# First row tiles as halves, scale-only normalisation, first scales ahead of bias sums, three transfers behind the rows

## The edit

The first normalisation works on five jobs of 2, 2, 4, 4 and 4 tiles instead of four of 4. It multiplies by the scale alone: the mean is not subtracted from the rows, since the qkv weights are now centred by a product on TensorE (`centre-0`), as the other two weights were already. Three of the five normalisations run on ScalarE, two on VectorE; the low part of the qkv weights moves from GpSimd to VectorE. GpSimd makes all first scales before the first bias sum and zeroes `vnext` later. The head masks, the projection weight and the bias are issued from the SyncE queue behind the rows instead of from ScalarE's. The warm-up on TensorE has 8 products instead of 16. The lists of all engines are written anew, also behind the first block, with some squares, copies and one half rotation on other engines than before; only their beginnings are shown.

```diff
-NORM_JOBS = [GROUPS, MLP_JOBS[0], GROUPS, MLP_JOBS[1]]
+NORM_JOBS = [[(0, 2), (2, 2)] + GROUPS[1:], MLP_JOBS[0], GROUPS, MLP_JOBS[1]]
+J0 = len(NORM_JOBS[0])
-WARM_UP = 16
+WARM_UP = 8
     "pe": """
-keep_warm-3 turn-0-0 keep_warm-4 kv-0-0 q-0 turn-0-1 kv-0-1 turn-0-2 kv-1-0 q-1 kv-1-1 kv-2-0 kv-2-1 turn-0-3 q-2
-acc-0 acc-1 kv-3-0 kv-3-1 q-3 acc-2 acc-3 centre-1 ao-0 ao-1 at-0 centre-2 pr-0 at-1 turn-1-0 ao-2 f1-0-0 f1-0-1
+centre-0 turn-0-0 keep_warm-3 turn-0-1 kv-0-0 kv-0-1 turn-0-2 q-0 turn-0-3 kv-1-0 kv-1-1 q-1 kv-2-0 kv-2-1 turn-0-4
+q-2 acc-0 acc-1 kv-3-0 kv-3-1 q-3 acc-2 acc-3 centre-1 ao-0 ao-1 centre-2 at-0 keep_warm-4 pr-0 at-1 turn-1-0 ao-2
...
     "act": """
-w_hi-0 hi-0-0 kv_exp-0-0 hi-0-1 q_exp-0 kv_exp-0-1 hi-0-2 kv_exp-1-0 q_exp-1 kv_exp-1-1 kv_exp-2-0 hi-0-3 q_exp-2
-kv_exp-2-1 kv_exp-3-0 kv_exp-3-1 q_exp-3 w_hi-1 aT_copy-0 w_hi-2 hi-1-0 aT_copy-1 relu-0-0 relu-0-1 hi-1-1 sq-0-0
+norm-0-0 w_hi-0 hi-0-0 norm-0-1 hi-0-1 norm-0-2 kv_exp-0-0 hi-0-2 q_exp-0 hi-0-3 kv_exp-0-1 kv_exp-1-0 q_exp-1
+kv_exp-1-1 hi-0-4 kv_exp-2-0 kv_exp-2-1 q_exp-2 kv_exp-3-0 kv_exp-3-1 q_exp-3 w_hi-1 aT_copy-0 w_hi-2 hi-1-0 aT_copy-1
...
     "dve": """
-stats-0-0 stats-0-1 norm-0-0 stats-0-2 lo-0-0 norm-0-1 stats-0-3 norm-0-2 lo-0-1 k_phi-0-0 k_phi-0-1 lo-0-2 norm-0-3
-k_phi-1-0 q_phi-0 k_phi-1-1 q_phi-1 k_phi-2-0 lo-0-3 q_phi-2 k_phi-2-1 k_phi-3-0 k_phi-3-1 diag q_phi-3 heads-0
+stats-0-0 stats-0-1 stats-0-2 w_lo-0 lo-0-0 stats-0-3 lo-0-1 stats-0-4 k_phi-0-0 norm-0-3 lo-0-2 lo-0-3 k_phi-0-1
+norm-0-4 k_phi-1-0 q_phi-0 k_phi-1-1 lo-0-4 k_phi-2-0 q_phi-1 k_phi-2-1 k_phi-3-0 k_phi-3-1 diag q_phi-2 q_phi-3
...
     "pool": """
-vnext_zero rstd-0-0 centre rstd-0-1 w_lo-0 rstd-0-2 rstd-0-3 ids bias-0 rstd-1-0 sq-0-1 bias-1 bias-2 rstd-1-1
-rstd-1-2 sq-1-3 bias-3 lo-1-3 rstd-1-3 rstd-2-0 rstd-1-4 sq-4-0 sq-4-1 rstd-2-1 row_sum-0 row_sum-1 row_sum-2
+centre rstd-0-0 ids rstd-0-1 rstd-0-2 rstd-0-3 rstd-0-4 bias-0 bias-1 bias-2 rstd-1-0 rstd-1-1 rstd-1-2 lo-1-3 bias-3
+rstd-1-3 vnext_zero rstd-2-0 sq-3-3 rstd-1-4 rstd-2-1 sq-4-3 row_sum-0 row_sum-1 row_sum-2 row_sum-3 lo-2-2 rstd-2-2
...
@@ SyncE
-            for g in range(G):
-                sp.dma_start(xs[:, TG * g:TG * g + TG, :], x_t[:, TG * g:TG * g + TG, :]).then_inc(x_in[g], 16)
+            for j, (t0, nt) in enumerate(NORM_JOBS[0]):
+                sp.dma_start(xs[:, t0:t0 + nt, :], x_t[:, t0:t0 + nt, :]).then_inc(x_in[j], 16)
+            for dst, src in ((heads_sb[:], heads), (wp[:], w_proj), (bias[:], b_proj.partition_broadcast(P))):
+                sp.dma_start(dst, src).then_inc(small_in, 16)
@@ ScalarE
             act.dma_start(RAW[0], w_qkv).then_inc(wa_in, 16)
-            act.dma_start(heads_sb[:], heads).then_inc(small_in, 16)
-            act.dma_start(wp[:], w_proj).then_inc(small_in, 16)
-            act.dma_start(bias[:], b_proj.partition_broadcast(P)).then_inc(small_in, 16)
...
+                    act.wait_ge(centred[k], 1)
+                    src = (P1, H1, MB)[k][:, 0:n]
...
+                elif step[0] == "norm":
...
+                    for t in range(nt):
+                        k = t0 + t
+                        last = nc.scalar.activation(xn[:, j % 2, t, :], xs[:, k, :], ACT.Copy, scale=rstd[:, n, k:k + 1])
+                    last.then_inc(*one(done["norm", n, g]))
@@ VectorE
-                    for t in range(nt):
-                        k = t0 + t
-                        last = nc.vector.tensor_scalar(xn[:, j % 2, t, :], xs[:, k, :], mom[:, n, k, 0:1],
-                                                       rstd[:, n, k:k + 1], ALU.subtract, ALU.mult)
-                    last.then_inc(*one(done["norm", n, g]))
+                    nc.vector.tensor_tensor(
+                        xn[:, j % 2, 0:nt, :], xs[:, t0:t0 + nt, :],
+                        rstd[:, n, t0:t0 + nt].unsqueeze(2).to_broadcast([P, nt, C]), ALU.mult).then_inc(
+                            *one(done["norm", n, g]))
```

More of the change, by code:

```diff
@@ L120 @@
     "pe": """
-keep_warm-3 turn-0-0 keep_warm-4 kv-0-0 q-0 turn-0-1 kv-0-1 turn-0-2 kv-1-0 q-1 kv-1-1 kv-2-0 kv-2-1 turn-0-3 q-2
-acc-0 acc-1 kv-3-0 kv-3-1 q-3 acc-2 acc-3 centre-1 ao-0 ao-1 at-0 centre-2 pr-0 at-1 turn-1-0 ao-2 f1-0-0 f1-0-1
-turn-1-1 f1-0-2 f1-0-3 pr-1 f1-1-0 f1-1-1 f2-0-0 f2-0-1 at-2 f1-1-2 turn-1-2 ao-3 pr-2 f1-1-3 f1-2-0 turn-1-3 f1-2-1
-f1-2-2 f2-1-0 f1-2-3 f2-1-1 at-3 f1-3-0 f2-2-0 f2-2-1 f2-2-2 f2-2-3 f1-3-1 pr-3 turn-2-0 f1-3-2 f1-3-3 qkv-0-0
-turn-1-4 qkv-0-1 qkv-0-2 qkv-0-3 f2-3-0 f2-3-1 f2-3-2 f2-3-3 f1-4-0 f1-4-1 tqk-0-0 tqk-0-1 f1-4-2 turn-2-1 f1-4-3
@@ L126 @@
[L126 to L135, removed]
@@ L136 @@
-pt-14-2 s-15-3 pt-14-3 pv-14-1 f2-7-0 pv-14-2 pv-14-3 f1-8-1 f2-7-1 pt-15-0 pt-15-1 f1-8-2 f2-7-2 f2-7-3 f1-8-3
-pt-15-2 pt-15-3 turn-3-4 pv-15-0 pv-15-1 pv-15-2 f2-8-0 f2-8-1 pv-15-3 f1-9-0 turn-3-5 f1-9-1 f1-10-0 f1-10-1 f2-9-0
-f2-10-0 count-9 count-10
+centre-0 turn-0-0 keep_warm-3 turn-0-1 kv-0-0 kv-0-1 turn-0-2 q-0 turn-0-3 kv-1-0 kv-1-1 q-1 kv-2-0 kv-2-1 turn-0-4
+q-2 acc-0 acc-1 kv-3-0 kv-3-1 q-3 acc-2 acc-3 centre-1 ao-0 ao-1 centre-2 at-0 keep_warm-4 pr-0 at-1 turn-1-0 ao-2
+f1-0-0 turn-1-1 f1-0-1 pr-1 f1-0-2 f1-0-3 at-2 f1-1-0 f1-1-1 f2-0-0 f2-0-1 pr-2 turn-1-2 f1-1-2 f1-1-3 ao-3 f1-2-0
@@ new lines @@
+f1-2-1 turn-1-3 f1-2-2 f1-2-3 f2-1-0 f2-1-1 at-3 f1-3-0 f2-2-0 f2-2-1 f2-2-2 f2-2-3 f1-3-1 f1-3-2 turn-2-0 pr-3 f1-3-3
+qkv-0-0 turn-1-4 qkv-0-1 qkv-0-2 qkv-0-3 f2-3-0 f1-4-0 f1-4-1 f2-3-1 f2-3-2 f2-3-3 tqk-0-0 tqk-0-1 f1-4-2 turn-2-1
+f1-4-3 s-0-0 s-1-0 qkv-1-0 qkv-1-1 pt-0-0 qkv-1-2 qkv-1-3 pv-0-0 f2-4-0 s-2-0 f2-4-1 f2-4-2 f2-4-3 pt-1-0 tqk-1-0
+tqk-1-1 pv-1-0 pt-2-0 s-3-0 s-3-1 turn-2-2 pv-2-0 s-4-0 s-4-1 pt-3-0 s-5-0 pv-3-0 qkv-2-0 turn-3-0 s-5-1 qkv-2-1
+pt-4-0 qkv-2-2 pt-4-1 qkv-2-3 pv-4-0 f1-5-0 s-6-0 pt-5-0 pt-5-1 s-6-1 pv-4-1 f1-5-1 f1-5-2 tqk-2-0 tqk-2-1 pv-5-0
@@ new lines @@
+pv-5-1 f1-5-3 pt-6-0 s-7-0 pt-6-1 s-7-1 pv-6-0 s-7-2 pv-6-1 s-8-0 turn-2-3 s-8-1 pt-7-0 s-8-2 pt-7-1 s-9-0 pv-7-0
+pv-7-1 pt-8-0 s-9-1 turn-3-1 pt-8-1 pt-8-2 s-9-2 pv-8-0 qkv-3-0 qkv-3-1 f2-5-0 qkv-3-2 f1-6-0 pt-9-0 qkv-3-3 f2-5-1
+pv-8-1 pt-9-1 f1-6-1 s-10-0 s-10-1 pv-8-2 f2-5-2 f2-5-3 pt-9-2 tqk-3-0 s-10-2 tqk-3-1 pv-9-0 pv-9-1 pv-9-2 pt-10-0
+s-11-0 pt-10-1 s-11-1 pv-10-0 pt-10-2 s-11-2 s-11-3 pv-10-1 pv-10-2 s-12-0 pt-11-0 pt-11-1 s-12-1 pt-11-2 f1-6-2
+s-12-2 pv-11-0 s-12-3 pv-11-1 pv-11-2 f1-6-3 pt-12-0 pt-12-1 s-13-0 pt-12-2 pt-12-3 turn-3-2 s-13-1 s-13-2 pv-12-0
@@ L139 @@
+s-13-3 pv-12-1 pv-12-2 s-14-0 pv-12-3 pt-13-0 f1-7-0 pt-13-1 pt-13-2 s-14-1 f2-6-0 s-14-2 s-14-3 f2-6-1 pv-13-0
+pt-13-3 f1-7-1 f2-6-2 pv-13-1 f2-6-3 pv-13-2 pv-13-3 f1-7-2 pt-14-0 pt-14-1 turn-3-3 s-15-0 f1-7-3 pv-14-0 pt-14-2
+s-15-1 f1-8-0 pt-14-3 f1-8-1 f2-7-0 s-15-2 f2-7-1 f1-8-2 s-15-3 f2-7-2 pv-14-1 pv-14-2 pt-15-0 f1-8-3 pv-14-3 pt-15-1
+f2-7-3 pv-15-0 pv-15-1 turn-3-4 pt-15-2 pt-15-3 f2-8-0 f2-8-1 pv-15-2 pv-15-3 f1-9-0 turn-3-5 f1-9-1 f1-10-0 f1-10-1
+f2-9-0 f2-10-0 count-9 count-10
 """,
@@ L140 @@
     "act": """
-w_hi-0 hi-0-0 kv_exp-0-0 hi-0-1 q_exp-0 kv_exp-0-1 hi-0-2 kv_exp-1-0 q_exp-1 kv_exp-1-1 kv_exp-2-0 hi-0-3 q_exp-2
-kv_exp-2-1 kv_exp-3-0 kv_exp-3-1 q_exp-3 w_hi-1 aT_copy-0 w_hi-2 hi-1-0 aT_copy-1 relu-0-0 relu-0-1 hi-1-1 sq-0-0
-relu-0-2 relu-0-3 sq-0-2 sq-0-3 relu-1-0 sq-1-0 relu-1-1 sq-1-1 aT_copy-2 relu-1-2 hi-1-2 relu-1-3 relu-2-0 hi-1-3
-full-1-3 relu-2-1 sq-2-0 relu-2-2 sq-2-1 relu-2-3 sq-2-3 relu-3-0 sq-3-0 aT_copy-3 relu-3-1 hi-2-0 sq-3-1 relu-3-2
-relu-3-3 qkv_copy-0-0 hi-1-4 qkv_copy-0-1 sq-3-3 qkv_copy-0-2 qkv_copy-0-3 y-3 relu-4-0 relu-4-1 qk_hi-0-0 qk_hi-0-1
@@ new lines @@
+kv_exp-1-1 hi-0-4 kv_exp-2-0 kv_exp-2-1 q_exp-2 kv_exp-3-0 kv_exp-3-1 q_exp-3 w_hi-1 aT_copy-0 w_hi-2 hi-1-0 aT_copy-1
+hi-1-1 relu-0-0 relu-0-1 sq-0-0 relu-0-2 relu-0-3 sq-0-3 relu-1-0 relu-1-1 aT_copy-2 hi-1-2 relu-1-2 sq-1-1 relu-1-3
+sq-1-3 relu-2-0 relu-2-1 hi-1-3 full-1-3 relu-2-2 sq-2-2 relu-2-3 sq-2-3 y-1 relu-3-0 sq-3-0 aT_copy-3 relu-3-1 sq-3-1
+hi-2-0 relu-3-2 sq-3-2 relu-3-3 qkv_copy-0-0 hi-1-4 qkv_copy-0-1 qkv_copy-0-2 qkv_copy-0-3 relu-4-0 sq-4-0 relu-4-1
+sq-4-1 qk_hi-0-0 qk_hi-0-1 relu-4-2 hi-2-1 relu-4-3 sq-4-2 e-0-0 qkv_copy-1-0 qkv_copy-1-1 pt_copy-0-0 qkv_copy-1-2
@@ new lines @@
+qkv_copy-1-3 e-1-0 pt_copy-1-0 qk_hi-1-0 qk_hi-1-1 e-2-0 y-4 pt_copy-2-0 hi-2-2 e-3-0 full-2-2 pt_copy-3-0 e-4-0
+qkv_copy-2-0 hi-3-0 full-3-0 qkv_copy-2-1 pt_copy-4-0 qkv_copy-2-2 qkv_copy-2-3 e-5-0 pt_copy-4-1 pt_copy-5-1 relu-5-0
+pt_copy-5-0 relu-5-1 qk_hi-2-0 qk_hi-2-1 e-6-0 pt_copy-6-0 pt_copy-6-1 relu-5-2 e-7-0 relu-5-3 hi-2-3 pt_copy-7-0
+pt_copy-7-1 e-8-0 pt_copy-8-0 sq-5-3 hi-3-1 qkv_copy-3-0 e-9-0 qkv_copy-3-1 relu-6-0 qkv_copy-3-2 qkv_copy-3-3 sq-6-0
+e-9-1 relu-6-1 sq-6-1 pt_copy-9-2 qk_hi-3-0 qk_hi-3-1 e-10-0 e-10-1 pt_copy-10-2 e-11-0 e-11-1 pt_copy-11-0
@@ L156 @@
+pt_copy-11-1 relu-6-2 pt_copy-11-2 e-12-0 e-12-1 pt_copy-12-0 pt_copy-12-1 pt_copy-12-2 hi-3-2 relu-6-3 e-13-0 e-13-1
+pt_copy-13-0 relu-7-0 pt_copy-13-1 e-14-0 relu-7-1 e-14-1 hi-3-3 relu-7-2 sq-7-1 sq-7-2 relu-7-3 pt_copy-14-2 relu-8-0
```

(88 more changed lines are left out.)

24 lines of the change are left out of this document (15 added, 9 removed).

## What the kernel has to compute

```python
x = x + attn_a(layernorm(x))   # q,k = elu+1 of x Wqkv^T; 16 heads; sum k^T v over all rows;
                               # out = q (k^T v) / (q sum k); then Wproj and bproj
x = x + ffn(layernorm(x))      # h = relu(x W_fc^T)^2; y = h W_proj^T; 5 spike steps counted
x = x + attn_b(layernorm(x))   # rotary q and k, causal mask with one key ahead, softmax, times v
x = x + ffn(layernorm(x))
```

## Where the time went without the edit

| | |
|---|---|
| median of 3 runs (lowest to highest) | 188.46 us (188.46 to 189.22) |
| profiled execution, its own time | 188.38 us |
| its span in the trace | 186.6 us |
| TensorE busy | 176.9 us (95%) |
| VectorE busy | 143.9 us (77%) |
| ScalarE busy | 110.4 us (59%) |
| GpSimd busy | 68.4 us (37%) |

### One profiled run, no edit

How to read it: one execution, slowest core, us unless ns; L and a number is a source line. 1 busy time by engine, 2 the same in 40 slices (tenths; PEclk the granted TensorE clock), 3 DMA queues, 4 the chain that set the end, 5 groups by cost and what they waited for, 6 DMA issues and landing times.

```text
span 186.6 us, 3930 instructions
## 1 busy us (share of the span) xinstructions
PE 176.9 (95%) x1270; PEld 156.9 (84%) x1270; DVE 143.9 (77%) x419; ACT 110.4 (59%) x253; POOL 68.4 (37%) x139
## 2 busy tenths in 40 slices
...
## 3 DMA queue, kind: packets, MB, share of 16 engines
...
## 4 chain that ended last, share of the span: by engine, by line
PE 80%; DVE 10%; ACT 4%; issue 4%; POOL 2%; DVEq 0%; ACTq 0%; POOLq 0%
PE bank_m L1069 16%; PE bank_o L1139 15%; PE bank_p L1127 8%; PE bank_s L929 6%; PE bank_s L931 5%; PE bank_s L930 5%; PE bank_h L929 3%; PE bank_h L931 3%; PE bank_h L930 3%; PE bank_m L964 3%; PE bank_h L1000 2%; DVE xn L731 2%; PE bank_p L1102 1%; DVE stat L707 1%; PE bank_h L1047 1%
## 5 line engine op out<-in xcount | busy, mean ns | idle before, releaser
L1139 PE MATMUL bank_o<-vone,pt 128*128 128x128 f32 x272 | 35.0, 274 | 0.0
L1139 PEld LDWEIGHTS bank_o<-vone,pt 128*128 128x128 f32 x272 | 33.9, 191 | 1.2
L1069 PE MATMUL bank_m<-wd,hid 128*128 128x128 f32 x256 | 31.7, 276 | 0.4 <-DVE y L801 0.4
L1069 PEld LDWEIGHTS bank_m<-wd,hid 128*128 128x128 f32 x256 | 30.4, 192 | 1.4 <-DVE y L801 0.6
L641 ACT ACTIVATE relu<-bank_h 128x512 f32<-128x512 f32 (+1 forms) x40 | 20.1, 514 | 12.2 <-PE bank_h L931 10.9
L821 DVE SCALAR_TENSOR_TENSOR spiked<-y,spiked 128x512 bf16<-128x512 f32 (+1 forms) x36 | 21.3, 597 | 0.4
L696 ACT COPY pt<-bank_p 128x512 f32<-128x512 f32 (+3 forms) x25 | 13.2, 532 | 12.7 <-PE bank_p L1127 12.5
L477 POOL TENSOR_TENSOR mom<-stat 128x4 f32<-128x4 f32 (+2 forms) x11 | 3.8, 342 | 42.6 <-DVE stat L707 42.6
L929 PE MATMUL bank_s<-kh,qh 128*128 128x512 f32 (+3 forms) x43 | 18.0, 418 | 0.4
L707 DVE BATCH_NORM_STATS2 stat<-xs 128x6 f32<-128x128 f32 x64 | 14.1, 279 | 3.4 <-DMA xs<-in_x 3.2
L687 ACT ACTIVATE kphi<-kphi,negm 128x1024 f32<-128x1024 f32 (+4 forms) x12 | 11.3, 938 | 8.1 <-DVE negm L898 8.1
...
## 6 DMA issues: line engine op xcount, KB each, us to landing
...
```

Of the source, the lines that this page charges most:

```text
L1069: last = nc.tensor.matmul(MB[:, C * t:C * t + C], hid[:, j % 2, m, P * t:P * t + P], wd[:, m, :], start=(m == 0), stop=(m == M - 1))
L1139: last = nc.tensor.matmul(O[:, C * (i % TG):C * (i % TG) + C], pt[:, n % 3, P * b:P * b + P], v[:, k, :], start=(k == 0), stop=(k == i))
```

## Timing with the edit

New time over old: 0.9926, so faster.

| | before | changed |
|---|---|---|
| median, first comparison | 188.83 us (7 runs, 188.46 to 189.51) | 187.75 us (7 runs, 187.18 to 187.92) |
| ratio, 95% interval | | 0.9926 [0.9899, 0.9954] |
| median, second comparison (beside the experiments) | 188.57 us (23 runs) | 188.09 us (12 runs, 187.17 to 188.51) |
| ratio, 95% interval | | 0.9968 [0.9955, 0.9981] |
| span of the profiled execution | 186.6 us | 185.9 us |

By the medians the change makes the kernel 0.5 to 1.1 us faster. The forecast was 1.9 us. The ratio is not that of the medians (it lies close to that of the means), so the two can differ: the interval of the first comparison allows 0.9 to 1.9 us, that of the second 0.4 to 0.8 us.

A forecast was written before the change was run, and what follows sets the result against it. The first 25 us were taken as a filling pipeline, with ScalarE setting the stretch after the first product and TensorE the bound later. 1.9 us won there, the rest neutral: 188.46 - 1.9 = 186.6 us, range 184.9 to 188.3.

The forecast's parts named there:

- first chain: From the statistics at 4.11 us over scale and normalisation to the first key/value product at 10.11 us; predicted 2.4 us shorter.
- time won before the first attention sum stays won: Start of the kernel: time gained while the pipeline fills should last to the end, unless the new order opens gaps.
- the reordered rest is neutral: Behind the first part of the kernel: the new order of the later lists was taken to gain or cost nothing.
- the first key/value product starts 2.4 us earlier: TensorE's first key/value product: near 7.7 instead of 10.11 us, from halved row tiles, less about 0.2 us for centred weights.
- loses three of its four normalisations and is no longer in the way: VectorE, 4.61 us busy from 15 to 20 us, was to lose three normalisations and stop holding up the stretch.
- the bias sums come later: The bias sums were to run later without harm, since their readers stand at 24 us and beyond; no size given.
- ScalarE's row of work moves by 1.9 us: ScalarE, first key exponential to last value copy, 11.9 us of work: start 11.13 to 9.2, end 23.06 to about 21.1 us.
- The feared slow TensorE rate after a shorter warm-up: TensorE's first products at the slow rate, plus gaps from reordered later lists: 3 us, ending at 189.5 us; chance of slower 0.12.

## Afterwards

### Why the forecast had the direction and missed a good part of the gain

The change gains because its first chain is shorter: with rows in halves the first key/value product starts at 8.00 instead of 10.11 us, and with the first jobs made whole again the kernel took 190.23 us against 188.09. It gains 0.5 to 1.1 us and not the forecast 1.9, because three bias sums on GpSimd now run beside the last VectorE steps of that chain and hold them up: with only these sums put later it took 186.59 us. In the profile of the changed kernel TensorE's last transposition of the chain starts 0.62 us earlier than before. The hold-up took 0.97 us of idle time on TensorE; the remaining 0.3 us to the forecast is about what the first chain fell short of (2.11 for 2.4 us).

**That time won before the first attention sum stays won: right.** From the start of the last transposition of the first norm to the end it was 170.88 us before and 170.85 us changed, and in four further profiled executions 170.81 to 170.98. So the reordered rest is neutral, as forecast. With the old later lists behind the new first part, the kernel took 187.46 us, a ratio of 0.9963 beside 0.9968 for the changed kernel.

**That the first key/value product starts 2.4 us earlier: nearly right, 2.11 us** (8.00 for 10.11). Statistics and moments of two tiles took 0.5 us less than of four, the scale 0.3 us less, the normalisation 0.4 us less (0.69 on ScalarE for 1.11 on VectorE), and the rows were there 0.76 us sooner. Transposing and splitting were put 0.7 us shorter, less 0.2 us for the centred weights, and gave 0.10 us: from the end of the first normalisation to the first product it took 2.12 us before and 2.02 us changed. There the first half had to wait for the second, whose transposition stands ahead of the product in TensorE's list and started at 7.81 us, after its scale (ready at 7.02 us) and its normalisation. The weight product is not what held it: it took 1.58, 1.35 and 0.88 us in three profiles, and that transposition started at 7.81, 7.85 and 7.77 us.

**That VectorE "loses three of its four normalisations and is no longer in the way": this step failed.** The count was off, since two of its four groups stay on VectorE, and one of them is the last. More than that, it is the main cause of the missing gain. The forecast also had the bias sums come later. The change puts three of them in a row on GpSimd at 12.30 to 16.27 us, where before only one ran (14.59 to 16.00), so the first came 2.29 us earlier. Beside them a VectorE key sum took 1.40 instead of 0.41 us and the last normalisation 1.77 instead of 0.69 us: 2.07 us on VectorE, of which TensorE felt 0.97 us as idle time before the last transposition. That transposition started 0.61, 0.60 and 0.61 us after the end of the third sum in three profiles in which the sums began at 12.30, 11.78 and 14.94 us. With the same sums started only near 25 us both steps were short again (0.42 and 0.69 us), TensorE had no idle time there, and the kernel took 186.59 us, 1.99 us below the kernel before by the medians and 1.3 to 2.2 us by the interval; 1.9 us was forecast for the change. With two of the sums moved forward in the kernel before, and nothing else changed, it went from 188.58 to 189.96 us, its last normalisation from 1.10 to 3.06 us. I had read the bias sums as harmless because their readers come late; what counted was whom they ran beside.

The Trainium skill, "SBUF — State Buffer", section "SBUF: two separate sides", says that VectorE and GpSimd share one pair of ports, locked for a whole instruction, and names VectorE steps with two SBUF inputs, or in a two-port mode, as those that contend. The traces agree: the steps with two SBUF tiles grew by 0.99 and 1.08 us, those with a PSUM input not at all (0.69 us at 13.12 us, beside a sum). "VectorE: DVE Perf Modes" of the Trainium skill, section "Mode 2×_2P — use both read ports for one tensor", has fp32 steps with one SBUF tensor and scalars use both ports; the normalisation that went from 1.10 to 3.06 us is of that form. One row does not fit a lock for the whole instruction, as far as GpSimd's spans can be trusted, which are rough: in the second profile of the changed kernel a GpSimd scale of 128x4 elements ran from 10.75 to 11.80 us, and the VectorE normalisation that began inside it, at 10.83 us, took its usual 0.68 us.

**That ScalarE's row of work moves by 1.9 us: its start was 1.40 us earlier** (first key exponential 9.73 for 11.13, forecast 9.2), **its end only 0.55** (22.51 for 23.06). Its stretch grew from 11.9 to 12.8 us, since it stood for 1.01 us before the high part of the last rows, waiting for the same late transposition. ScalarE followed; it did not set the stretch.

**The feared slow TensorE rate after a shorter warm-up**, the forecast's way to end slower (3 us on 186.6 is 189.6, not the 189.5 us given), did not turn the result. In the changed kernel the products ran at the fast rate from the first key/value product on. It did show once the first jobs were made whole again: products of 256 columns started 0.21 us apart instead of 0.12, and the kernel took 190.23 us, 2.1 us above the changed one. So the gain is gone without the halves, but how much of it is the size of the jobs and how much the rate that came with it is not shown. Nor was the shorter warm-up, or the later transfers, tried alone.
